# Seven loop periods written out, and no warming products in them

## The diff under test

The three loops with `Fori` become Python loops, so that each engine's stream holds the seven periods (eight for GpSimd) one behind the other, and every number in a wait, and every index of a batch, is a constant. The helpers lose their branches for register values. The semaphore increments on `tensor_waited`, `pool_waited` and `vector_waited`, on which nobody waits, go. `WARM["beside"]`, the list for the merged periods, becomes zeros; the lists for the two threads alone stay.

```diff
 WARM = {
-    "beside": [0, 0, 2, 2, 2, 1, 0, 0, 2, 1, 2, 5, 0, 0, 2, 0, 1, 2, 0, 0, 1, 0, 2, 0, 0, 0, 0, 0, 0, 0, 0, 2, 0, 0, 2, 1, 0, 0, 0, 0, 0, 0, 0,
...
+    "beside": [0] * 115,
...
         def at(it, name, n=None):
...
-            if isinstance(it, tuple):
-                return it[0] * per + (it[1] * per + before + n)
             return it * per + before + n
...
         def warm(it, bank, added=False):
-            n = WARM["alone" if isinstance(it, int) else "beside"][place["warm"]]
+            n = WARM["alone" if it == B - 1 else "beside"][place["warm"]]
...
                         pe.wait_ge(sem("att_mrow"), at(it, "att_mrow", pb + p + 1))
-                        pe.sem_inc(sem("tensor_waited"), 1)
...
-            with pe.Fori(0, B - 1) as it:
-                interleave(first_pe(pe, (it, 1), it), second_pe(pe, it), ORDER["tensor"])
+            for it in range(B - 1):
+                interleave(first_pe(pe, it + 1, it), second_pe(pe, it), ORDER["tensor"])
             alone(second_pe(pe, B - 1))
...
-            with act.Fori(0, B - 1) as it:
-                entered = tables["now"]
-                interleave(first_act(act, (it, 1)), second_act(act, it), ORDER["scalar"])
-                log_exp_tables()
-                assert tables["now"] == entered
+            for it in range(B - 1):
+                interleave(first_act(act, it + 1), second_act(act, it), ORDER["scalar"])
...
-            with pool.Fori(0, B) as it:
+            for it in range(B):
                 a2_pool(pool, it)
...
-            with dve.Fori(0, B - 1) as it:
-                interleave(first_dve(dve, (it, 1), it), second_dve(dve, it), ORDER["vector"])
+            for it in range(B - 1):
+                interleave(first_dve(dve, it + 1, it), second_dve(dve, it), ORDER["vector"])
```

More of the change, by code:

```diff
@@ L164 @@
 WARM = {
-    "beside": [0, 0, 2, 2, 2, 1, 0, 0, 2, 1, 2, 5, 0, 0, 2, 0, 1, 2, 0, 0, 1, 0, 2, 0, 0, 0, 0, 0, 0, 0, 0, 2, 0, 0, 2, 1, 0, 0, 0, 0, 0, 0, 0,
-               0, 0, 0, 0, 1, 0, 3, 3, 0, 5, 0, 2, 0, 0, 0, 0, 0, 0, 0, 8, 2, 0, 4, 0, 3, 8, 4, 3, 2, 0, 2, 0, 4, 1, 1, 0, 0, 0, 1, 0, 0, 0, 0,
-               0, 0, 0, 0, 0, 0, 0, 0, 0, 4, 2, 7, 3, 5, 5, 5, 0, 0, 0, 4, 4, 2, 0, 0, 0, 1, 0, 0, 2],
+    "beside": [0] * 115,
     "alone": [0, 0, 0, 5, 4, 5, 2, 5, 4, 0, 2, 5, 2, 1, 0, 0, 0, 0, 0, 1, 0, 1, 0, 0, 0, 0, 1, 0, 1, 0, 0, 0, 0, 0, 0, 0, 0, 0, 0, 0, 0, 0, 0,
@@ L357, in step @@
                 return seen[own]
-            return it[0] * STEPS[own] + (it[1] * STEPS[own] + seen[own]) if isinstance(it, tuple) else it * STEPS[own] + seen[own]
+            return it * STEPS[own] + seen[own]
         def enter(own):
@@ L468, in x_dve @@
             yield
-            now = mods[:, 0:14, it:it + 1] if isinstance(it, int) else mods[:, 0:14, bass.ds(dve.snap(it[0] + it[1]), 1)]
+            now = mods[:, 0:14, it:it + 1]
             nc.vector.tensor_copy(mod1_now[:].rearrange("p (a o) -> p a o", o=1), now).then_inc(sem("vector1"), 1)
@@ L1560, in a2_pool @@
             pool.wait_ge(sem("att_stQ"), at(it, "att_stQ", 1))
-            pool.sem_inc(sem("pool_waited"), 1)
             for par in range(2):
@@ L1596, in att_dve @@
                     if causal:
-                        dve.sem_inc(sem("vector_waited"), 1)
                         L = 128 * (i + 1)
@@ L1869, in m2_dve @@
             yield
-            now = mods[:, 12:24, it:it + 1] if isinstance(it, int) else mods[:, 12:24, bass.ds(it, 1)]
+            now = mods[:, 12:24, it:it + 1]
             nc.vector.tensor_copy(mod2_now[:].rearrange("p (a o) -> p a o", o=1), now).then_inc(sem("vector2"), 1)
@@ L2122, in f3_dve @@
             yield
-            nc.vector.tensor_copy(rope_now, (rope[:, it:it + 1] if isinstance(it, int) else rope[:, bass.ds(it, 1), :, :]).rearrange("p o a b -> p (o a) b")).then_inc(sem("f3_rope"), 1)
+            nc.vector.tensor_copy(rope_now, rope[:, it:it + 1].rearrange("p o a b -> p (o a) b")).then_inc(sem("f3_rope"), 1)
             yield
```

## The computation

```python
for l in range(4):                 # a different attn_l and ffn_l in each layer
    mod = (_silu(c_l) @ wmod_l).reshape(8, 6, 1, -1)
    sa, ca, ga, sb, cb, gb = ...
    h = _layernorm(x) * (1 + ca) + sa
    x = x + ga * attn_l(h)         # linear attention, RWKV6, causal 16 heads of 8, 8 heads of 16
    h = _layernorm(x) * (1 + cb) + sb
    x = x + gb * ffn_l(h)          # two expert layers with top-k, one with adapters, one that picks tokens
```

## Where the time went without the edit

| what | value |
|---|---|
| time, median of 3 | 2998.46 us (2991.5 to 3000.62) |
| profiled execution | 2987.57 us, span 2985.5 us |
| mean granted clock | 0.904 |
| TensorE busy | 2609.0 us, 87% |
| VectorE busy | 1835.9 us, 61% |
| ScalarE busy | 1235.1 us, 41% |
| GpSimd busy | 191.3 us, 6% |

### Its profile

One profiled execution on the slowest core, in us unless ns is written; L12 is line 12 of the kernel. 1 busy time (PEld: TensorE's weight loads), 2 busy tenths in 40 slices (PEclk: granted clock), 3 DMA queues, 4 the chain that ended last, 5 costly groups with the idle time before them and its releaser, 6 DMA issues.

```text
span 2985.5 us, 49636 instructions
## 1 busy us (share of the span) xinstructions
PE 2609.0 (87%) x16302; PEld 1274.8 (43%) x16302; DVE 1835.9 (61%) x4474; ACT 1235.1 (41%) x2482; POOL 191.3 (6%) x532
## 2 busy tenths in 40 slices
PE   2777999989998999989998899979998899988887
PEld 2433454535444354444545354443544344342324
DVE  3245657666657657676576666676576666675454
ACT  0323534444443543445344444435444453434242
POOL 0000200011000200002000110002000120002000
PEclk8779987999979998999979999999989999898998
DMA  5000000000000000000000000000000000000000
GB/s 197 4 1 4 16 1 1 1 9 15 1 2 5 5 15 1 1 9 11 5 1 1 9 15 1 2 9 1 15 1 1 5 16 1 1 5 1 14 1 4
DMA packets 19468, 30.52 MB, mean 10 GB/s; under 512 B 3366, under 2 KB 13555, under 8 KB 18548
## 3 DMA queue, kind: packets, MB, share of 16 engines
q1 hardware_dynamic: 19188, 27.01, 2.6%
HBM read 24.91 MB, written 2.10 MB: 9 GB/s over the span
## 4 chain that ended last, share of the span: by engine, by line
PE 70%; DVE 15%; ACT 7%; issue 6%; SPq 1%; DVEq 0%; DMA 0%; ACTq 0%
PE bank L1471 10%; PE bank L1502 5%; PE bank L383 5%; PE bank L1446 4%; PE bank L1450 3%; PE bank L406 3%; PE bank L412 2%; PE bank L1698 2%; PE bank L1699 2%; PE bank L658 2%; PE bank L1409 2%; PE bank L638 1%; PE bank L1694 1%; PE bank L1405 1%; PE bank L1695 1%
## 5 line engine op out<-in xcount | busy, mean ns | idle before, releaser
L1536 ACT ACTIVATE wide<-bank 128x512 f32<-128x512 f32 (+3 forms) x768 | 337.3, 489 | 330.6 <-PE bank L1450 329.8
L1599 DVE CUSTOM_DVE_ANT_0 bank<-bank,const 128x128 f32<-128x128 f32 (+3 forms) x512 | 249.5, 507 | 173.0 <-PE bank L1502 162.0
L1471 PE MATMUL bank<-wide 128*64 128x512 f32 (+3 forms) x1536 | 341.6, 519 | 8.9 <-issue 8.9
L383 PE MATMUL bank<-stack_rows,identb 128*128 128x512 bf16 x1054 | 301.7, 412 | 9.1 <-issue 5.5
L1502 PE MATMUL bank<-tiles 128*128 128x512 bf16 (+4 forms) x768 | 220.3, 360 | 36.1 <-DVE small L1599 16.5
L1602 DVE TENSOR_REDUCE small<-bank 128x1 f32<-128x512 f32 x256 | 169.3, 687 | 109.1 <-PE bank L1502 108.9
L1446 PE MATMUL bank<-tiles 128*128 128x512 bf16 (+4 forms) x768 | 185.3, 337 | 9.3 <-ACT wide L1536 6.6
L1571 POOL TENSOR_SCALAR_AFFINE_SELECT wide<-wide 128x128 f32<-128x128 f32 x512 | 154.1, 309 | 529.4 <-ACT wide L1536 523.3
L1563 POOL TENSOR_TENSOR wide<-state,const 128x1024 f32<-128x1024 f32 x16 | 37.0, 2332 | 2050.3 <-PE bank L1405 2050.3
L383 PEld LDWEIGHTS bank<-stack_rows,identb 128*128 128x128 bf16 x1054 | 102.1, 105 | 149.1 <-issue 71.8
L1502 PEld LDWEIGHTS bank<-tiles 64*128 64x128 bf16 (+1 forms) x768 | 58.0, 97 | 208.8 <-DVE small L1599 80.3
(11 more groups left out here) (478 smaller groups left out, 4805.6 us busy)
## 6 DMA issues: line engine op xcount, KB each, us to landing
wide<-in_L_ffn_attention_mask SPq DMA_DIRECT2D x8, 1024.0 KB, 5.3
f<-in_L_ffn_f SPq DMA_DIRECT2D x1, 2048.0 KB
f<-in_f_down SPq DMA_DIRECT2D x1, 2048.0 KB
x_tok<-in_L_attn_x SPq DMA_DIRECT2D x8, 256.0 KB, 2.8
out<-X SPq DMA_DIRECT2D x8, 256.0 KB, 3.4
tiles<-in_f_raw SPq DMA_DIRECT2D x1, 1728.0 KB
tiles<-in_stack_const SPq DMA_DIRECT2D x1, 1536.0 KB
wide<-in_wmod SPq DMA_DIRECT2D x1, 1536.0 KB
```

What stands on the lines that cost most here:

```text
L383: nc.tensor.matmul(ps[bank][:], (zerosb if added else identb)[:], stack_rows[:, 0, 0, :], start=not added, stop=not added, skip_group_chec ...
L1471: nc.tensor.matmul(ps[7][64 * half:64 * half + 64, o:T], values[:, c:c + 64], exps[:, (2 * v + half) % 8, o:T], start=v % (steps // 2) == ...
L1536: nc.scalar.activation(exps[:, e % 8, o:T], ps[T_BANK[half]][:, o:T], ACT.Exp).then_inc(sem("att_exp"), 1)
L1599: nc.vector.tensor_tensor_reduce(ps[S_BANK[half]][:, 0:L], ps[S_BANK[half]][:, 0:L], k("causal")[:, T - L:T], 1.0, -3.0e38, ALU.add, ALU.m ...
```

## Expected

TensorE was taken to set the pace in the merged periods. From 2998 us, less 101 for the products and 53 for constants, plus 112 for clock falls, came 2956 us; it predicted 2960 us, range 2870 to 3045 us.

## On the chip

Change in run time: +3.0%.

| kernel | time, median | range | mean granted clock, profiled execution |
|---|---|---|---|
| before | 2994.98 us (4 runs) | 2962.87 to 3000.62 | 0.904 |
| changed | 3076.34 us (4 runs) | 3069.68 to 3078.14 | 0.835 |

The ratio is 1.0296, with a 95% interval of 1.0248 to 1.0343: the change costs about 3%. The profiled execution of the changed kernel has a span of 3067.9 us. From the page of the changed kernel: the span, the busy times, the profile over the span in 40 slices, the queues that fetch instructions, and the shares of the chain of waits.

What follows compares the result with a forecast made beforehand.

Steps and rivals of the forecast that it cites:

- TensorE sets the pace in the merged periods: In the merged periods TensorE is busy for 1657.52 of 1825 us, at a granted clock of 0.92.
- The products hold 14.5 us a period of the path, 101 us in seven: Warming products hold 4.2% of the merged periods' chain of waits; removing them saves 101 us, their other time filling gaps.
- With emptier gaps the clock falls twice more in a period: On TensorE, two more clock falls a period, each losing about 8 us of work: 112 us back in seven periods.
- The way to the other side that the prediction named: Gaps keep TensorE's clock: four more falls a period cost 224 us, gains stay 154 us, 3068 us; slower by over 0.3%: 0.30.
- Constants in the waits, and no branch, give 53 us: In the loop, "issue" falls from 6.8% to 4.6% of the chain: 7.6 us a period, 53 us in seven.
- The longer code costs nothing in fetching: No cost in fetching the written-out code, as the chain nowhere waits for the loop's instructions.

## Review

### Why the prediction was wrong

The kernel became 3% slower (3076.34 us against 2994.98 us) because the 131 warming products a period were left out. With them put back and the loop still written out it took 2963.49 us; with the loop kept and only the products left out, 3111.52 us. Leaving them out costs 113 to 122 us, writing out the loop gives 26 to 35 us. Without the products TensorE ran longer at the lower of its two clock levels (mean granted clock 0.835 in place of 0.904), in stretches where VectorE and ScalarE wait for it: over one period the clock took 61 us in place of 31 us. The prediction was 2960 us, in a range of 2870 to 3045 us.

- **TensorE sets the pace in the merged periods.** Right for most of a period, but not the whole of it. The ends of a period are a chain of short steps on TensorE, VectorE and ScalarE, and that is where the loss sits: in one period, which grew by 13.2 us, it is 5.7 us in the first 25 us and 8.3 us in the last 47 us, against 1.3 us gained in the attention between.
- **The products hold 14.5 us a period of the path, 101 us in seven.** No run shows this term by itself. Where the clock was full with and without them, leaving out eight saved 1.3 us; leaving out the 70 that stand between the ends of a period didn't change the time. An account by the clock gives a like size: a span is its clock times its length, plus the part that the clock takes away, span x (1 - clock). With the loop written out, the first is 0.904 x 2970.3 = 2685 us with the products and 0.835 x 3067.9 = 2562 us without, 123 us less. But it doesn't tell idle time from work.
- **With emptier gaps the clock falls twice more in a period, each fall is 16 us at the half level (1.2 in place of 2.4 GHz) and loses 8 us, and that costs 112 us.** This is the step that failed: the direction was right, the size was half of what came. The part taken by the clock is (1 - 0.904) x 2970.3 = 285 us with the products and (1 - 0.835) x 3067.9 = 506 us without: 221 us more, where 112 us were put in. In the third merged period it is 0.09 x 345.2 = 31 us with them and 0.17 x 358.4 = 61 us without: 30 us more, where 16 us were put in. The price of a fall was misread. It came from two stretches of 20 us in a row of the kernel before, at clocks of 0.50 and 0.77. They hold 20 + 9.2 = 29.2 us at the half level, which lose 14.6 us and not 8 us, and it is one fall: the clock is 0.50 from 820 to 849 us without a break. At that price the same two falls cost 204 us, and the same sum gives 3048 us, slower than before. The number of two had no row behind it, and the place where the clock fell although products stood in the code says nothing of the gaps that the products kept warm. Three of the four stretches of a period that were set beside each other lost clock without them: the first stretch (0.95 to 0.68), the middle (0.71 to 0.60) and the end (0.91 to 0.71). The way to the other side that the prediction named, four falls more at the same 8 us, 224 us and 3068 us in all, comes near what was measured (32 us a period against 30 us), but by luck in its terms: its price of a fall is the same misread one.
- **Constants in the waits, and no branch, give 53 us.** Half of that: 26 us with the products in, between medians, and 15.2 us between the two profiled executions. The 53 us came from the shares of "issue" on the chain, 6.8% in the loop against 4.6% behind it. With the products in and the loop written out the share is 2.6%, which by the same reckoning would be over 14 us a period, and the period is shorter by 3.7 us only. Most of that is not the register arithmetic spread over the period but the turn of the loop on VectorE: 2.24 us idle and a copy 1.8 us longer, which make the first stretch of a period about 3 us longer.
- **The longer code costs nothing in fetching.** Nothing speaks against it: 2.57 MB of instructions were moved, against 3.50 MB, and with the products in the written-out kernel is the faster one. It is the loop that shows packets of instructions at each turn, where VectorE is idle; whether it waits for them isn't shown.

The cause was tested in two more ways. With 61 of the 131 products a period, those at its two ends, the written-out kernel took 2963.16 us, as fast as with all of them; with the other 70 alone 3038.95 us. With all 131 at 64 columns in place of 512 it took 3044.76 us. So the time follows the clock in particular stretches, and neither the count of products, nor their places as such, nor the mean clock alone gives it: the kernel with 61 products has 0.889 and the one with 131 has 0.904, at the same time.

The Trainium skill, in "TensorE: Matmul & The Clock Gate", section "What's actually happening", says that the throttled clock is the default state and that activity releases it. The trace agrees: some 12 us before the end of a period the same two pairs of products take 3.79 us without the warming products and 1.99 us with them, between steps of VectorE and ScalarE of unchanged length. The section "HAM oscillation — how this bites in real kernels" of the same page reckons the loss as half of the throttled time. The trace nearly agrees where the work is dense: in two periods of the kernel before, the same 744 products take 92.5 us at a clock of 0.82 and 85.7 us at 0.90, which is 6.8 us, where half of the time at the lower level, 0.18 x 92.5 - 0.10 x 85.7, is 8.1 us. For the whole kernel half of it is the 221 us above, and the two profiled executions differ by 98 us, since leaving the products out saves time as well.

### What to carry to other kernels

A warming product is worth the clock that it keeps, less what it takes of the path. Judge each gap by what follows it. At the ends of a period here, TensorE's own steps are links of a chain and wait for other engines in between, so the products fill idle time and keep the clock for the links: 61 of the 131 gave the time of all. Between the ends, 70 products bought nothing: they kept some clock, and stood in the way for as much. To price a change that takes them out, count every gap that holds products now as a possible fall, rather than the falls that are left with them in, and read the whole length of a fall, over all the stretches that it touches. And take the share of "issue" on the chain of waits as an upper bound: most of it was filled by something else once it was gone, except where the loop turned.

### What was not expected of the hardware

- Periods of one execution, with the same code, differ by 7 us. In the kernel before, of six periods four took 348 us and two 341 us; most of the difference is one stretch in the middle, 92.5 us at a clock of 0.82 against 85.7 us at 0.90. Its runs spread in the same way, from 2960.8 us at a mean clock of 0.917 to 3002.51 us at 0.897, so a few runs of it can be off by more than writing out the loop gives.
- Taking the products out of a stretch and losing clock there can nearly cancel: at the ends of a period, losing 0.2 to 0.27 of the clock makes the stretch 18 to 23% longer; in one part of the middle, where 37 products went and 0.11 of the clock, it is 1%.
- The state of the clock carries over. The same 128 products in the last thread alone took 31.3 us at a clock of 0.52 in the changed kernel, 23.1 us at 0.91 in the kernel whose products stood in the middle of the period only, though that thread is the same code in both.
- VectorE's copy of the second thread's 12 columns, whose source is indexed by a register and which stands right behind the loop's branch, took 1.94 us, and 0.17 us with a constant index and no branch. Which of the two makes it slow is open: the like copy of 14 columns took 1.4 us on average in the loop and 1.6 us written out.
